# Path layer 2a in a recurrent two-tower kernel: from VectorE's add and max to one ScalarE activation

### What is the reference?

```python
def _leaky(x):
    return jnp.where(x >= 0, x, 0.2 * x)

def _tower(x, w_in, b_in, blocks):            # two blocks; all hidden sizes are 128
    h = _leaky(x @ w_in + b_in)
    for w1, b1, w2, b2 in blocks:             # layers 1a, 1b, then 2a, 2b
        h = _leaky(_leaky(h @ w1 + b1) @ w2 + b2 + h)
    return h

def step(prev_delta, xk):
    fk, k = xk
    d = jnp.where(k == 0, fk[:, DELTA_IDX], jax.lax.stop_gradient(prev_delta))
    fk = fk.at[:, DELTA_IDX].set(d)
    fe = _tower(fk[:, :4], fw_in, fb_in, flat_blocks)
    pe = _tower(fk[:, 4:], pw_in, pb_in, path_blocks)
    h = _leaky(jnp.concatenate([fe, pe], axis=-1) @ cw1 + cb1)
    delta = jax.nn.sigmoid(h @ cw2 + cb2)[:, 0]
    return (delta, delta)
```

### What does the change do?

For every pair of steps the path's layer 2a is now in `on_scalar`. ScalarE computes it in one Prelu activation from PSUM, with the bias column `pr2_b1` in the same instruction; VectorE leaves out its add and its max for that layer. ScalarE takes it at the place of the plan, `AFTER_MOST_A` of the step two before the pair, that is behind `keep` and ahead of stream A's `res1`. For the two pairs of the first steps whose 2a is planned at `AFTER_RES1_B`, ScalarE's loop has a new call there. TensorE's products and their order are the same; it waits on ScalarE's count where it waited on VectorE's.

```diff
-        on_scalar = [what for what in order if what[0] == "in" or what in ON_SCALAR]
+        on_scalar = [what for what in order if what[0] == "in" or what[0] == "2a" and what[2] == 2 or what in ON_SCALAR]
...
                 layer_a("B", k, s_2a, l_2a, z_2a, s_l_2a)
                 planned(k, AFTER_2B_A)
                 layer_a("A", k, s_head, l_head, z_head, s_l_head)
+                planned(k, AFTER_RES1_B)
                 layer_a("B", k, s_2b, res2, z_2b, s_res2)
```

### Where does the old version spend its time?

One profiled execution on the slowest core, in us unless ns is written; L12 is line 12 of the kernel. 1 busy time (PEld: TensorE's weight loads), 2 busy tenths in 40 slices (PEclk: granted clock), 3 DMA queues, 4 the chain that ended last, 5 costly groups with the idle time before them and its releaser, 6 DMA issues.

```text
span 508.5 us, 31484 instructions; the slowest of 8 cores (507.3 to 508.5 us)
## 1 busy us (share of the span) xinstructions
PE 504.3 (99%) x13864; PEld 477.0 (94%) x13864; DVE 341.7 (67%) x1422; ACT 335.1 (66%) x1741; POOL 8.4 (2%) x11
## 2 busy tenths in 40 slices
PE   8999999999999999999999999999999999999997
PEld 5999999999999999999999999999999999999996
DVE  5766666666676676676666666766766766666662
ACT  4666666666666666666666666666666666666665
POOL 6000000000000000000000000000000000000000
PEclk9999999999999999999999999999999999999999
DMA  3000000000000000000000000000000000000000
GB/s 75 9 3 4 5 4 10 4 4 4 5 5 3 11 5 5 4 3 5 4 5 11 4 3 5 4 4 5 9 4 6 4 4 5 3 4 5 4 4 3
DMA packets 1552, 3.36 MB, mean 7 GB/s; under 512 B 501, under 2 KB 1173, under 8 KB 1413
## 3 DMA queue, kind: packets, MB, share of 16 engines
q1 hardware_dynamic: 1080, 1.29, 1.0%
q10 hardware_dynamic: 336, 0.05, 0.1%
HBM read 1.31 MB, written 0.03 MB: 3 GB/s over the span
## 4 chain that ended last, share of the span: by engine, by line
PE 99%; ACT 0%; issue 0%; POOL 0%; ACTq 0%; POOLq 0%
PE ps_path L442 19%; PE ps_1a L442 17%; PE ps_2b L442 15%; PE ps_head L442 13%; PE ps_2a L442 13%; PE ps_1b L442 12%; PE ps_out L442 10%; ACT res L254 0%; PE ps_1a L492 0%; PE ps_2a L492 0%; PE ps_1b L492 0%; PE ps_1b L487 0%; PE ps_out L492 0%; PE ps_head L492 0%; PE ps_2b L492 0%
## 5 line engine op out<-in xcount | busy, mean ns | idle before, releaser
L377 DVE TENSOR_TENSOR most_in<-sigma,minus_ring 128x32 f32<-128x32 f32 x256 | 49.2, 192 | 108.4 <-ACT sigma L291 108.4
L254 ACT ACTIVATE l_1a<-ps_1a 128x32 f32<-128x32 f32 x256 | 50.6, 198 | 45.9 <-PE ps_1a L442 39.9
L442 PE MATMUL ps_1b<-l_1a,hidden_w 128*64 128x32 f32 x1024 | 77.5, 230 | 0.0
L442 PE MATMUL ps_2a<-res,hidden_w 128*64 128x32 f32 x1024 | 77.1, 229 | 0.2
L442 PE MATMUL ps_2b<-res,identity 128*64 128x32 f32 x1024 | 73.7, 223 | 0.0
L442 PE MATMUL ps_out<-l_head,sized_w 128*64 128x32 f32 x1024 | 73.0, 221 | 0.3 <-ACT l_head L254 0.3
L442 PE MATMUL ps_1a<-sigma,sized_w 128*64 128x32 f32 x1024 | 73.0, 221 | 0.0
L442 PE MATMUL ps_1a<-most_in,sized_w 128*64 128x32 f32 x1024 | 72.8, 221 | 0.0
L254 ACT ACTIVATE res<-ps_1b 128x32 f32<-128x32 f32 x256 | 50.5, 197 | 33.5 <-PE ps_1b L442 23.6
L442 PE MATMUL ps_head<-res,hidden_w 128*64 128x32 f32 x1024 | 71.1, 217 | 0.3
L382 DVE SCALAR_TENSOR_TENSOR f_in<-most_in,pos_size,rest_in 128x32 f32<-128x32 f32 x256 | 64.5, 252 | 9.0
(11 more groups left out here) (97 smaller groups left out, 1192.9 us busy)
## 6 DMA issues: line engine op xcount, KB each, us to landing
hidden_w<-hidden SPq DMA_DIRECT2D x3, 128.0 KB, 3.5
x_all<-x SPq DMA_DIRECT2D x4, 78.0 KB
hidden_w<-hidden SPq DMA_DIRECT2D x1, 256.0 KB, 4.1
hidden_w<-hidden SPq DMA_DIRECT2D x2, 64.0 KB, 2.4
x_all<-x SPq DMA_DIRECT2D x1, 64.0 KB, 3.1
x_all<-x SPq DMA_DIRECT2D x1, 52.0 KB
out<-delta SPq DMA_DIRECT2D x3, 8.0 KB
in_w<-inputs ACTq DMA_DIRECT2D x1, 32.0 KB, 3.3
```

Of the source, the lines that this page charges most:

```text
L254: return act.activation(dst, src, ACT.Prelu, bias=0.0, scale=1.0, alpha=NEG)
L377: dve.tensor_tensor(half(most_in, which), of, half(ring(minus_ring, k), which), ALU.max)\
L442: last = pe.matmul(dst[at:at + TILE, :], w[:, at:at + TILE], src, start=start, stop=True, skip_group_check=True)
```

### How long did it take before?

| | before |
|---|---|
| median of 3 runs | 510.73 us (510.72 to 511.01) |
| the profiled execution's own time | 510.3 us |
| its span on the slowest core | 508.5 us (all cores 507.3 to 508.5) |
| TensorE matmul busy | 504.3 us, 99% |
| TensorE weight load busy | 477.0 us, 94% |
| VectorE busy | 341.7 us, 67%, 1422 instructions |
| ScalarE busy | 335.1 us, 66%, 1741 instructions |
| granted TensorE clock, all cores | 0.998 to 1.000 |

### What happened to the run time?

The edit hardly moved the run time (+0.37%).

| | before | after |
|---|---|---|
| median | 510.73 us (510.29 to 511.01, 5 runs) | 512.55 us (512.36 to 512.99, 5 runs) |
| ratio | | 1.0037, 95% interval 1.0022 to 1.0051 |
| span of the slowest core | 508.5 us | 510.6 us |
| VectorE busy | 341.7 us | 307.2 us |
| ScalarE busy | 335.1 us | 342.2 us |

A forecast was written before the change was run, and what follows sets the result against it. The prediction took ScalarE's order ahead of stream A's res1, with TensorE's order behind it, to set the time. It summed 510.7 + 4.4 = 515.1 us and predicted 515.0 us, range 511.0 to 519.5.

The forecast's parts named there:

- TensorE sits just behind ScalarE where stream A passes: Stream A's flat 2a weight load, at 252.26, follows ScalarE's res1, ended at 252.21; delaying res1 delays TensorE's whole order.
- VectorE's relief gives the end nothing: Behind the 2a add and max, VectorE still waits 0.47 us for the next path product, so relieving it saves nothing.
- Res1 can start 0.08 us later: On ScalarE, delta frees the engine at 251.83; adding 0.26 for the new activation, res1 starts at 252.09 instead of 252.01.
- There are some 63 pairs: The delay of stream A's res1 was counted once per pair of steps: 63 x 0.07 = 4.4 us.
- Nothing that I see on the way round gives it back: The 0.07 us taken per pair for res1's later start was claimed to reach the kernel's time with none recovered.

### Why the direction was right and the size wrong

The prediction said 515.0 us, 4.3 more than before, with a range from 511.0 to 519.5. It measured 512.55, 1.82 more: inside the range, but less than half of the forecast move.

**The main cause** is where and for how long ScalarE is held. The new 128x128 activation with a bias column stands directly ahead of res1, the activation of flat layer 1b for stream A. It holds ScalarE for 0.25 us and makes res1 start 78 ns and end 51 ns later in every regular pair of steps; of this 29.8 ns reach the pair's period, and 61 such pairs are 1.82 us. With the same activation moved behind res1 the kernel took 510.96 us beside 510.48 for the kernel before (ratio 1.0008, 0.9999 to 1.0017). With it left in place, but without the bias column, which made its record 250 ns instead of 343, it took 510.68 beside 510.48 (1.0001, 0.9992 to 1.0009).

**"TensorE sits just behind ScalarE where stream A passes": right.** The load of the flat 2a weights comes 51 ns behind the end of res1 in both kernels, although TensorE counts as busy for 99% of the span. That share didn't say that TensorE's work sets the time.

**"VectorE's relief gives the end nothing": right.** With ScalarE's activation kept and VectorE's old add and max done as well, the kernel took 1.0045 times the kernel before (1.0031 to 1.0059, 512.64 us), against 1.0037 (1.0022 to 1.0051, 512.55 us) without them.

**"Res1 can start 0.08 us later": right in its sum.** It was 78.3 ns. The two parts of it missed by a little and cancelled, which is luck: the delta activation ahead held ScalarE for 196 ns where 180 had been taken, and the new one held it for 250 where 260 had been taken.

**"There are some 63 pairs": 61 of them.** In two of the first pairs ScalarE takes the layer at another place, behind stream A's head activation, where the kernel lost 164 ns each, 0.33 us in all.

**"Nothing that I see on the way round gives it back": wrong; this step failed.** The sum multiplied 63 pairs by 70 ns of later start, as if each nanosecond reached the period. Only 29.8 of the 78.3 did, and three parts of the rest can be read from the means of the two traces, up to 0.4 ns:

- 27.6 ns: the record of res1 is shorter here, where it starts as soon as the new activation lets it, 169.8 ns instead of 197.4. What TensorE waits for is its end, and that is only 50.7 ns later.
- 12.8 ns: the two streams moved against each other. ScalarE takes the sigma and the delta of stream B ahead of the new activation, so its start is tied to stream B (delta at 339.6 and 339.5 ns behind the first weight load of path product 2a). Stream A's load for flat layer 1b from l_1a, the activation of layer 1a, now comes 12.8 ns later on that scale, at 363.4 instead of 350.6, so that much of the delay is stream A's own lateness and not new.
- 8.5 ns: the rest, from 51.1 - 12.8 = 38.3 to 29.8. Stream A wins it back on its way; 5.4 of it show between its loads of layer 2b and of the head, 610.6 ns apart before and 605.2 after.

Stream B could let stream A pass this way because TensorE had been waiting for it too. Its load of 1b from l_1a, first in one step of the kernel before, then in one after the change:

```profile
252.39 0.20 ACT L254 ACTIVATE l_1a<-ps_1a 128x32 f32<-128x32 f32 x1 [0.18 <-PE ps_1a L442]
...
252.49 0.20 PEld L442 LDWEIGHTS ps_1b<-f_in,identity 128*64 128x64 f32 x4
...
252.64 0.20 PEld L442 LDWEIGHTS ps_1b<-l_1a,hidden_w 128*64 128x64 f32 x4
```

```profile
253.46 0.20 ACT L254 ACTIVATE l_1a<-ps_1a 128x32 f32<-128x32 f32 x1
...
253.61 0.20 PEld L443 LDWEIGHTS ps_1b<-f_in,identity 128*64 128x64 f32 x4
...
253.73 0.20 PEld L443 LDWEIGHTS ps_1b<-l_1a,hidden_w 128*64 128x64 f32 x4
```

In the means this load came 149.5 ns behind the load before it and comes 116.7 behind it now, which is what neighbours that wait for nothing show. So of the 51.1 ns by which stream A's load is late, stream B's takes over 18.3, and 32.8 of waiting are gone. That slack is small and fixed. With one more small activation ahead of the new one, which held ScalarE for another 77.1 ns, the pair period grew by 78.1 ns over the changed kernel's, and the time was 517.49 us. The first 78 ns of later start cost 30 and the next 78 cost 78; told by the end of res1, the first 51 cost 30 and the next 81 cost 78. That the slack of the waits was used up is the reading of the loads; no run changed that slack by itself.

The reading to learn is that a later start is not yet the term of the sum. What the waiting engine sees is the end of the record, and what counts for the kernel is how much later the same point comes around again. The rows of the kernel before already showed that stream B's load waited, 0.15 us behind its neighbour where others come 0.11 to 0.12 behind; a second chain that also waits can absorb part of a delay of the first.

### What carries over to other kernels?

Relieving VectorE, an engine that waits for others, was worth nothing here, and the work had a price on the engine that took it: look for the gap in that engine's order behind which the next instruction still starts on time, here the one behind res1. Ahead of an activation on the critical chain, count how long the new one holds the engine with its operands, since the bias column alone decided between 510.68 and 512.55 us. The price is one of the place: 30 ns in a regular pair, 164 ns in the two early pairs, where the activation had stream B's res2 directly behind it. In an experiment, look for what it adds itself: here 62 waits that were already met cost 5.2 us, more than the effect that was sought.

### What did the runs show of the hardware?

- A bias column costs ScalarE 92.5 ns: the 128x128 Prelu from PSUM at the same place took 342.7 ns with the column and 250.2 without. The Trainium skill's page "ScalarE: Activation LUTs", section "What ACT_TABLE_LOAD costs", puts a pointer operand at about 93 ns; the trace agrees. The same section of the Trainium skill has back-to-back activations overlap by about 93 ns: the new activation (p_mid) was 342.7 ns long and res1 started 249.7 behind it, an overlap of 93.0, and there the trace agrees. It is not the same everywhere: sigma was 197.6 ns long and delta started 93.8 behind it, an overlap of 103.8.
- A 128x32 activation took 197.4 ns when it had waited for its input, and 169.8 to 173.2 ns when it started directly behind p_mid. Standing directly behind another is not enough for the shorter record: the same p_mid took 342.7 ns as third of an unbroken row (sigma, delta, p_mid), but 362.3 ns directly behind a res1 that had itself waited.
- A wait of TensorE on a second semaphore, met 1.64 us before, became an instruction of 51 ns of its own in a dense row of weight loads. The load behind it came 83.3 ns later, and the kernel with 62 of them took 517.85 us, where the same work with the count on a semaphore already waited on took 512.64: 5.2 us by 62 is 84 ns for each.
